# A pairwise-interaction recommender tower: 32 row sums move from VectorE to GpSimd as halving additions

**Profiler page.** The page is one execution under the profiler, slowest core; times in us unless marked ns, Lnnn a source line. Parts: engine busy times, 40 slices in busy tenths (PEclk is TensorE's granted clock), DMA queues, the critical chain, the costliest instruction groups (busy, mean ns, idle before and its releaser), DMA issues.

```text
span 1221.2 us, 45331 instructions
## 1 busy us (share of the span) xinstructions
PE 1123.9 (92%) x17376; PEld 401.1 (33%) x17376; DVE 957.6 (78%) x833; ACT 928.2 (76%) x6893; POOL 633.7 (52%) x742
## 2 busy tenths in 40 slices
PE   0468899999999999999999999999999999999999
PEld 0112333333333333333343333333333333333333
DVE  0258899999875688999967579999985768999970
ACT  0158878987676688999957588998967678998971
POOL 7877776555566555555556545544545554520000
PEclk9988999999999999999999999999999999999999
DMA  4122222222212222223222122222221212212100
GB/s 172 26 67 70 70 71 68 88 87 68 86 44 64 64 55 75 66 65 104 64 62 86 43 63 85 64 62 83 64 85 42 86 41 62 85 57 67 58 13 0
DMA packets 34199, 81.80 MB, mean 67 GB/s; under 512 B 12144, under 2 KB 12672, under 8 KB 33856
## 3 DMA queue, kind: packets, MB, share of 16 engines
q1 hardware_dynamic: 13472, 57.88, 14.3%
q0 software_dynamic: 20480, 21.01, 7.6%
q10 hardware_dynamic: 32, 0.01, 0.0%
HBM read 78.84 MB, written 0.01 MB: 65 GB/s over the span
## 4 chain that ended last, share of the span: by engine, by line
PE 53%; ACT 19%; DVE 11%; issue 11%; POOL 5%; DMA 0%; DVEq 0%; ACTq 0%
PE Ups L714 21%; ACT PB L555 17%; PE Zps L734 11%; PE Ups L707 9%; PE Ups L755 8%; DVE P L652 6%; DVE PB L641 3%; POOL VN L537 3%; DVE zB L625 2%; PE Ups L762 2%; PE Ups L693 2%; ACT P L574 1%; POOL stage L537 1%; ACT V L567 1%; POOL rest L534 1%
## 5 line engine op out<-in xcount | busy, mean ns | idle before, releaser
L555 ACT ACTIVATE PB<-PB 128x64 f32<-128x64 f32 x3344 | 801.1, 244 | 102.8 <-DVE PB L641 99.9
L652 DVE TENSOR_TENSOR P<-Ups,V 128x1024 f32<-128x1024 f32 x504 | 600.6, 1216 | 186.0 <-PE Ups L714 183.5
L537 POOL DMA_INDIRECT stage<-tbl,idx x512 | 483.2, 944 | 359.6 <-PE Ups L714 149.6
L555 ACT ACTIVATION_READ_ACCUMULATOR PB<-PB 128x1 f32 x3344 | 635.2, 190 | 0.0
L714 PE MATMUL Ups<-V,wf 64*32 64x512 f32 x8384 | 546.0, 600 | 32.4 <-ACT V L567 16.7
L641 DVE TENSOR_TENSOR PB<-Ups,VN 128x1024 f32<-128x1024 f32 x256 | 311.3, 1217 | 39.4 <-PE Ups L707 32.3
L707 PE MATMUL Ups<-wf,V 64*32 64x512 f32 x4096 | 279.2, 600 | 7.3 <-ACT V L567 2.8
L734 PE MATMUL Zps<-P,sel 64*32 64x512 f32 x4192 | 283.4, 591 | 0.0
L714 PEld LDWEIGHTS Ups<-V,wf 64*32 64x32 f32 x8384 | 149.5, 107 | 325.6 <-issue 168.0
L537 POOL DMA_INDIRECT VN<-tbl,idx x128 | 121.1, 946 | 93.1 <-PE Ups L714 39.0
L734 PEld LDWEIGHTS Zps<-P,sel 64*32 64x32 f32 x4192 | 81.6, 108 | 140.3 <-issue 134.2
(11 more groups left out here) (23 smaller groups left out, 110.1 us busy)
## 6 DMA issues: line engine op xcount, KB each, us to landing
wf<-w_units SPq DMA_DIRECT2D x84, 640.0 KB
stage<-tbl,idx POOLq DMA_INDIRECT x512
VN<-tbl,idx POOLq DMA_INDIRECT x128, 2.4
w1s<-w SPq DMA_DIRECT2D x1, 1792.0 KB, 11.0
w2s<-w SPq DMA_DIRECT2D x1, 512.0 KB, 11.9
idx<-ids SPq DMA_DIRECT2D x1, 320.0 KB, 3.0
z<-dense_t SPq DMA_DIRECT2D x4, 32.0 KB
y<-z ACTq DMA_DIRECT2D x4, 2.0 KB
```

Source lines behind the costliest of these rows:

```text
L537: pool.indirect_dma_start(out=natural_rows(m, t)[:, D * f:D * f + D], out_offset=None, in_=tables[field][:, :], in_offset=bass.IndirectOff ...
L555: last = act.activation(p, p, ACT.Copy, accum_out=zB[:, t, at:at + 1])
L652: dve.tensor_tensor(p, Ups[:, slot, :, :rows], v, ALU.mult).then_inc(mul_done, 1)
```

**Timings so far.**

| What | us |
|---|---|
| median of 3 runs | 1220.74 (1220.73 to 1221.18) |
| span of the profiled execution (first to last instruction) | 1221.2 |
| the slowest of the three runs, which equals that span to the digit shown | 1221.18 |
| PE busy | 1123.9 |
| DVE busy | 957.6 |
| ACT busy | 928.2 |
| POOL busy | 633.7 |

**Task.**

```python
e = jnp.stack([tbl_0[ids[:, 0]], ..., tbl_39[ids[:, 39]]], axis=1)
viW = jnp.einsum('bpd,pde->bpe', e[:, i_idx, :], W)
z = jnp.einsum('bpe,bpe->bp', viW, e[:, j_idx, :])
h = jnp.concatenate([z, dense_ctx], axis=1)
h = jnp.maximum(h @ W_top1 + b_top1, 0.0)
h = jnp.maximum(h @ W_top2 + b_top2, 0.0)
y = h @ W_top3
```

**Change tried.** A new predicate `on_pool(i)` takes the 32 row sums with i >= 64 and i % 6 == 5 from VectorE. GpSimd does each of them as six additions: the 64 numbers of a row are halved in place in `PB` five times (32 + 32, 16 + 16, ... 2 + 2), and the sixth addition writes the 16 sums into `zB`. Between two of them GpSimd waits for its own semaphore `halved`. The first waits for the product (`mul_done`).

`schedule()` also places each sum among the gathers. The sum of B unit i becomes due 2.0 us after TensorE's step of that unit on the time line, and is put ahead of the next gather; it is counted on GpSimd's time line with `SUM_US` = 3.0. As that line decides when a field pair counts as landed, the transposes and marks behind it move too: 272 of the 592 marks are other ones, and 38 of 80 transposes stand elsewhere, by one to six steps. The last four sums (i = 233 to 251) come behind the last gather.

```diff
--- before.py
+++ after.py
@@ -162,10 +162,21 @@
     return i % 6 != 5
 
 
+def on_pool(i):
+
+    return i >= len(RAMP_SUMS) and not on_act(i)
+
+
 def act_sums(i):
-
-
     return sum(on_act(x) for x in range(i))
+
+
+def pool_sums(i):
+    return sum(on_pool(x) for x in range(i))
+
+
+def dve_sums(i):
+    return i - act_sums(i) - pool_sums(i)
 
 
 def v_slot(g, k):
@@ -294,6 +305,7 @@
     return transposed >= tr_before(m) and (m % PAIRS or m < 2 * PAIRS or transposed >= 0)
 
 
+SUM_US = 3.0
 STEP_US = {"main": 0.885, "red": 0.885, "tr": 0.65, "ztr": 1.0}
 GATHER_US, PAUSE_US, REST_US, LAND_US = 1.25, 0.2, 0.6, 6.0
 SPACE_US = (1.5, 1.6, 1.7, 1.8)
@@ -320,6 +332,7 @@
     for m in range(RUN_PAIRS):
         end += gathers(m) * (GATHER_US + PAUSE_US)
         landed[m] = end + 2.2
+    owed, sums = [], []
     out, marks, count, now, due, pair = [], [], {"main": 0, "red": 0, "mlp": 0, "ztr": 0}, 0.0, TIES_US, 0
     issued, pool = RUN_PAIRS, end
     for at, step in enumerate(steps):
@@ -343,6 +356,11 @@
         out.append(step)
         now += step_us(step)
         count[step[0]] += 1
+        if step[0] == "main" and UNITS[step[2]][1][0] == "b" and on_pool(B_INDEX[step[2]]):
+            owed.append((now + 2.0, B_INDEX[step[2]]))
+        while owed and owed[0][0] <= now:
+            sums.append((owed.pop(0)[1], len(marks)))
+            pool = max(pool, now) + SUM_US
         room = int(step_us(steps[at + 1]) / 1.9) if at + 1 < len(steps) else 0
         room = max(room, 1 + int((now - due) / SPACE_US[0]) if count["main"] < RAMP_UNITS else 0)
         if due > now + (0.9 if room > 1 else 0):
@@ -360,10 +378,11 @@
             if len(marks) == sum(gathers(m) for m in range(RUN_PAIRS, issued + 1)):
                 landed[issued] = pool + LAND_US
                 issued += 1
-    return out, marks
-
-
-PE_STEPS, GATHER_MARKS = schedule()
+    sums += [(i, len(marks)) for _, i in owed]
+    return out, marks, sums
+
+
+PE_STEPS, GATHER_MARKS, POOL_SUMS = schedule()
 TR_UNIT, _units = [], 0
 for _s in PE_STEPS:
     if _s[0] == "main":
@@ -457,6 +476,8 @@
         mul_done = sem("mul_done")
         sums_act = sem("sums_act")
         sums_dve = sem("sums_dve")
+        sums_pool = sem("sums_pool")
+        halved = sem("halved")
         z0_copied = sem("z0_copied")
         z0_done = sem("z0_done")
         v_done = sem("v_done")
@@ -517,7 +538,24 @@
                                pattern=[[-1, P128]], channel_multiplier=1).then_inc(ident_ready, 1)
             pool.wait_ge(idx_loaded, 16)
             pool.wait_ge(ident_ready, 1)
-            marks, rests = iter(GATHER_MARKS), 0
+            marks, rests, issued, summed = iter(GATHER_MARKS), 0, 0, 0
+
+            def row_sums(i):
+                n = B_AT[i]
+                g, (_, k, t) = UNITS[n]
+                at = 4 * JP * (B_ROWS - 1 - k)
+                pool.wait_ge(mul_done, n + 1)
+                wait(pool, ztr_done, g)
+                p = PB[:, i % PB_SLOTS, :, :].rearrange("p b (j e) -> p (b j) e", e=D)
+                adds = 5 * pool_sums(i)
+                for s in range(6):
+                    e = D >> s + 1
+                    if s:
+                        pool.wait_ge(halved, adds + s)
+                    if s < 5:
+                        pool.tensor_tensor(p[:, :, :e], p[:, :, :e], p[:, :, e:2 * e], ALU.add).then_inc(halved, 1)
+                pool.tensor_tensor(zB[:, t, at:at + 4 * JP], p[:, :, 0], p[:, :, 1], ALU.add).then_inc(sums_pool, 1)
+
             for m in range(GROUPS * PAIRS):
                 g, r = divmod(m, PAIRS)
                 if r == 0 and g > 1:
@@ -525,6 +563,10 @@
                 wait(pool, tr_done, tr_before(m))
                 for t in range(TILES[g]):
                     for f in range(2):
+                        while m >= RUN_PAIRS and summed < len(POOL_SUMS) and POOL_SUMS[summed][1] <= issued:
+                            row_sums(POOL_SUMS[summed][0])
+                            summed += 1
+                        issued += m >= RUN_PAIRS
                         mark = next(marks) if m >= RUN_PAIRS else None
                         if mark:
                             kind, count = mark
@@ -539,6 +581,8 @@
                             in_offset=bass.IndirectOffsetOnAxis(
                                 ap=idx[:, FIRST_ROW[g] // P128 + t, field:field + 1], axis=0),
                         ).then_inc(landed(m), 16)
+            for i, _ in POOL_SUMS[summed:]:
+                row_sums(i)
 
         @block.scalar
         def _(act):
@@ -635,8 +679,10 @@
                     i = B_INDEX[n] - PB_SLOTS
                     if i >= 0 and on_act(i):
                         dve.wait_ge(sums_act, act_sums(i + 1))
+                    elif i >= 0 and on_pool(i):
+                        dve.wait_ge(sums_pool, pool_sums(i + 1))
                     elif i >= 0:
-                        dve.wait_ge(sums_dve, i + 1 - act_sums(i + 1))
+                        dve.wait_ge(sums_dve, dve_sums(i + 1))
                     v = VN[:, g % 2, unit[2]:unit[2] + 1, :].to_broadcast([P128, 2, WB_COLS])
                     dve.tensor_tensor(PB[:, B_INDEX[n] % PB_SLOTS, :, :], Ups[:, slot, :, :], v, ALU.mult
                                       ).then_inc(mul_done, 1)
@@ -652,7 +698,9 @@
                     dve.tensor_tensor(p, Ups[:, slot, :, :rows], v, ALU.mult).then_inc(mul_done, 1)
                 if owed is not None:
                     row_sums(owed)
-                owed = n if unit[0] == "b" and not on_act(B_INDEX[n]) else None
+                owed = None
+                if unit[0] == "b" and not on_act(B_INDEX[n]) and not on_pool(B_INDEX[n]):
+                    owed = n
                 if n in Z0_BEFORE:
                     g = Z0_BEFORE[n]
                     z0 = z[:, z0_tile(g), :SIZES[g]]
@@ -737,7 +785,8 @@
                     last.then_inc(red_done, 1)
                 elif kind == "ztr":
                     pe.wait_ge(sums_act, act_sums(B0[g + 1]))
-                    pe.wait_ge(sums_dve, B0[g + 1] - act_sums(B0[g + 1]))
+                    pe.wait_ge(sums_dve, dve_sums(B0[g + 1]))
+                    wait(pe, sums_pool, pool_sums(B0[g + 1]))
                     for h in range(2):
                         for t in range(TILES[g]):
                             last = pe.transpose(Ups[:, slot, h, P128 * t:P128 * (t + 1)],
```

**Forecast.** TensorE was taken as the bound in full stretches, with VectorE and ScalarE nearly full: 1221.2 - 19.4 + 6.4 = 1208.2 us of span, median 0.5 lower, said as 1208. Forecast band 1204 to 1213; 8-in-10 range 1200 to 1222.

**Effect.** Change in run time: -0.94%.

| Kernel | median us | ratio to before, 95% interval |
|---|---|---|
| before | 1220.74 (1220.28 to 1221.18) | |
| changed | 1209.53 (1207.92 to 1210.29) | 0.9906 (0.9892 to 0.992) |

The account below looks back on a forecast made before the run.

Parts of the forecast that it names:

- What goes away: 19.4 us: 32 row sums leave VectorE; worth 19.4 us to TensorE, with 36 us as upper bound.
- The chain's 19.4: The chain of waits lies on VectorE's row sums for 2.2% of 340:1221 us, 19.4 us.
- The event's 22 us: One VectorE sum near 1120 us made TensorE 0.69 us late; 32 such sums give 22 us.
- What ScalarE gives back: 6.4 us: ScalarE, 93% busy in the full stretches, is late next; its third of the chain there gives back 6.4 us.
- moving a transpose by up to six steps costs PE nothing by itself: Moved transposes on TensorE cost nothing, as the unit needing each comes at least seven steps later.
- Rows 7: Trace rows: transposes start at 485.74, their copy at 489.01; the slot's next use at 489.62 has TensorE idle 1.35 us.
- What GpSimd pays: A sum's six additions and waits on GpSimd take 4.5 us, bounds 2.9 to 7.0; cost to the time put at nothing.
- three passes: A GpSimd addition makes two reads and one write at memset pace: 2.52 + 0.67 + 1.35 = 4.5 us a sum.
- The point at which GpSimd becomes the bound: Rival, full stretches with gathers: above 6.4 us a sum gathers fall behind and transposes wait; chance 0.16.
- The price of 17 times the excess: Some 17 sums in full stretches each pay their time over 6.4 us; at 8 us a sum, 27 us.
- GpSimd's additions do not block VectorE's products: Opposite of a rival: additions hold up VectorE's products, up to 102 us lost, 1250 us or more; chance 0.05.

Follow-up runs that it names:

- short ScalarE queue: A quarter of ScalarE's small row-sum instructions left out from B unit 64 on: kernel before 1209.1 us, changed kernel 1189.7, changed order with sums on VectorE 1210.7.
- at 6.9 us: Changed kernel with three more additions of 512 numbers on a scratch tile in each GpSimd sum: 1219.7 us, ratio 0.9988 to the kernel before.
- seven sums fewer on ScalarE: Changed kernel with `SUM_US` = 3.7 and every fifth sum on GpSimd from B unit 64 on, 39 in place of 32: 1203.7 us, ratio 0.9859.

**Why the prediction was right, and which of its terms were not.**

**What goes away: 19.4 us.** The mechanism was right. The size depends on ScalarE's queue: with the full one the work is worth 16.6 us, in the old order (sums left out) and in the new one alike; with a short one 20.9 us in the new order. The chain's 19.4 lies between them, so as the term stands, with ScalarE's share taken off afterwards, it was right to 2 us. The event's 22 us was as good.

**What ScalarE gives back: 6.4 us.** A short ScalarE queue raises the gain from 11.2 to 19.3 us, so the queue takes 8.1: the engine was right, and the size to about 2 us, but this is luck for more than a third of it. About 4 us are given back as the term says, by a queue that is nearly full; in which waits is not shown, for I had the faster pace lengthen the waits for copies, and with the sums merely left out these waits stayed at 24.5 us. The rest came with the moved transposes, which I had put at nothing. That move cost 5.1 us by itself. My sentence "moving a transpose by up to six steps costs PE nothing by itself" was wrong, and the step of the reasoning that failed is the wait that I looked at: I counted the steps to the unit that needs the transposed rows, at least seven, where what waits first is the third unit behind the transposes, which takes their PSUM slot. Rows 7, in the same prediction, show that very wait. In the forecast, 19.4 - 6.4 = 13.0 us; by the runs, 16.6 for the work less 5.1 for the order is 11.5, and 11.2 was measured.

**What GpSimd pays.** 4.5 us a sum was chosen, 3.67 measured. The additions' 3.2 us were right (3.28 measured), by two errors that cancel: the rate was too dear and the fixed part too cheap. The waits were too dear: 0.27 us was taken from a gather behind a memset, and between two additions it is 0.08. The two-input rate is (1287 - 739) / 256 = 2.14 ns a number and some 0.19 us fixed, where I had three passes of 0.83 and 0.11 us. The estimate by the Trainium skill (GPSIMD Engine Reference, section 3.1), 2.2 ns a number, agrees with it for the additions in `PB`. That the part is free holds as the additions go: one more addition changed nothing, and the kernel with `SUM_US` = 3.7 is as fast as the one without any sums. But the part is not free with its planning: without the move the transposes waited 3.3 us for gathers, and with `SUM_US` = 3.0 the move cost 5.1 us. With `SUM_US` = 3.7 neither price shows in the time.

**The point at which GpSimd becomes the bound**, 6.4 us a sum, is borne out in part. At 4.7 us a sum (508.00 to 512.67 with one more addition) nothing is lost, at 6.9 us transposes and products wait for GpSimd; where between them it begins was not tried. The price of 17 times the excess gives 8.5 us for 10.2 measured, but the delay is not spread as that price has it: 4.4 us come in the first full stretch, 2.5 between the two, where it has nothing, and 1.5 in the second.

**GpSimd's additions do not block VectorE's products.** The product of a B unit took 1214 ns in the middle before and 1216 after, here the first line from before (duration in ns: least, middle, longest), the second from the changed kernel:

```profile
L641 DVE TENSOR_TENSOR PB<-Ups,VN x256: 1208/1214/1226, 67.7 to 1172.7; 128x1024 f32<-128x1024 f32 x128
```

```profile
L687 DVE TENSOR_TENSOR PB<-Ups,VN x256: 1212/1216/1226, 68.4 to 1157.4; 128x1024 f32<-128x1024 f32 x128
```

In the changed kernel's trace, the 31 of these products that an addition overlaps took 1219 ns in the mean, the other 225 took 1220. So 105 us of GpSimd reading and writing the same tile's slots beside a nearly full VectorE cost its products nothing. Whether the products slow the additions was not tried. The Trainium skill (SBUF — State Buffer, "Who interferes with whom") says that a VectorE instruction with at most one input in SBUF, outside the two-port modes, does not contend with GpSimd, and the trace agrees.

**What stays open.** Why `SUM_US` = 3.7 is 5 us better than 3.0, for the part that does not come from the place around 800 us; through which waits ScalarE takes back the 4 us of the work; and whether seven sums fewer on ScalarE bought anything. Both kernels have an order of their own, and orders differ by 5 us where nothing else does. The granted clock is a rival for a part of it: it falls in other places in each profile, and where it falls its cost was not taken apart from that of the wait ahead of it.

**What to carry to other kernels.**

Work taken from an engine that is not the bound can pay for as long as its short stalls reach the bound through few slots; the chain's share of that work (19.4 us) was a good estimate of what it is worth with the next engine out of the way (20.9), and that engine, nearly as full, left 16.6. When a planner's cost is changed, or added, the order moves, and the order alone must be run before the gain is laid to the work moved: here it was -16.6 us for the work and +5.1 for the order. When a transpose or any other step with a PSUM slot is moved, the wait to look at is that of the next user of its slot, not only that of the unit that needs its result. A wait should not be placed ahead of its time in a queue by a fixed number of steps where steps have unlike lengths.

**What the runs showed of the hardware that was not expected.**

An addition of 512 numbers a partition on GpSimd takes 1287 ns in `PB`, where its two inputs are 16 runs of 32 with gaps of 32 between them, and 1042 ns on a tile without gaps, where both inputs are the same numbers; which of the two differences counts was not taken apart. GpSimd's wait for its own addition costs 0.08 us, a gather's wait for its own memset 0.27 us. In a wait of 4.33 us, in a stretch where TensorE was nearly always busy, the granted clock fell to its lower level for about 3 us, and the unit behind the wait took 1.96 us in place of 1.09.
